# Attention loops over pairs of batches, with PSUM banks that alternate across the border of two batches

### Which function is being tuned?

```python
# x: (32, 375, 192); 12 heads of 16; keep 262 of 375 tokens per batch
h = take_top(x, scores(layernorm(x)))                    # (32, 262, 192)
n = layernorm(h)
q, k, v = split(n @ w_qkv + b_qkv); q *= 16 ** -0.5
attn = einsum('bhnd,bhmd->bhnm', q, k)
attn = einsum('bhnm,hg->bgnm', attn, w_l) + b_l          # mixing of heads
attn = softmax(attn, axis=-1)
attn = einsum('bhnm,hg->bgnm', attn, w_w) + b_w          # mixing of heads
h = h + einsum('bhnm,bhmd->bnhd', attn, v) @ w_proj + b_proj
h = h + moe(layernorm(h))                                # 8 experts, top 2, silu(x Wg) * (x Wu) Wd
```

### Which lines change?

The loops over batches take two batches a turn, so that each `body` knows as a constant whether its batch is odd. A tile's bank is then `(odd + r) % 2` instead of `r % 2`: with 25 tiles a batch the two banks alternate without a break. The counts that a bank waits for become the plain `b * RT + r - 1`. The offsets into `kT`, which holds two batches, are constants instead of `(b & 1) * 4 * KEEP`. GpSimd's loop is doubled in the same way.

```diff
         def batches(eng, body):
-            body(0, False, True, True)
-            with eng.Fori(1, B - 1) as b:
-                body(b, True, True, True)
-            body(B - 1, True, True, False)
-            body(B, True, False, False)
+            body(0, 0, False, True, True)
+            with eng.Fori(0, (B - 2) // 2) as n:
+                body(2 * n + 1, 1, True, True, True)
+                body(2 * n + 2, 0, True, True, True)
+            body(B - 1, 1, True, True, False)
+            body(B, 0, True, False, False)
...
+        def side(odd, r, lag=0):
+            return (odd + r - lag) % 2
...
-            def exp_out(b, r):
+            def exp_out(b, r, at):
...
-                wait(act, t_psum, b * RT + before(r, P_RING))
-                nc.scalar.activation(prob[0:n, r % P_RING, 0:KEEP], bank[r % 2][0:n, 0:KEEP], ACT.Exp,
+                wait(act, t_psum, b * RT + r - P_RING + 1)
+                nc.scalar.activation(prob[0:n, r % P_RING, 0:KEEP], bank[at][0:n, 0:KEEP], ACT.Exp,
...
-            def scores(b, r):
+            def scores(b, r, odd):
...
-                wait(pe, exp_done, b * RT + before(r, 2))
+                wait(pe, exp_done, b * RT + r - 1)
...
-                    ins = pe.matmul(bank[r % 2][0:n, 0:KEEP], qh[:, q, 128 * r:128 * r + n],
-                                    kT[:, bass.ds((b & 1) * 4 * KEEP + k * KEEP, KEEP)], start=(i == 0), stop=(i == len(products) - 1))
+                    ins = pe.matmul(bank[side(odd, r)][0:n, 0:KEEP], qh[:, q, 128 * r:128 * r + n],
+                                    kT[:, (4 * odd + k) * KEEP:(4 * odd + k + 1) * KEEP], start=(i == 0), stop=(i == len(products) - 1))
...
-            def turn(b, r):
+            def turn(b, r, at):
...
-                wait(pe, p_lo_ready, b * RT + before(r, 2))
+                wait(pe, p_lo_ready, b * RT + r - 1)
                 for t in range(3):
-                    ins = pe.transpose(bank[2 + r % 2][0:TILE, 128 * t:128 * t + n], prob[0:n, r % P_RING, TILE * t:TILE * t + TILE], ident[0:n, 0:n])
+                    ins = pe.transpose(bank[2 + at][0:TILE, 128 * t:128 * t + n], prob[0:n, r % P_RING, TILE * t:TILE * t + TILE], ident[0:n, 0:n])
...
-                        scores(b, r)
+                        scores(b, r, odd)
                     for bb, q in lagging(b, r, LAG_T, prev, this):
-                        turn(bb, q)
+                        turn(bb, q, side(odd, r, LAG_T))
```

More of the change, by code:

```diff
@@ L58, in last_head @@
     return (128 * r + rows_of(r) - 1) // KEEP
[L61 to L65, removed]
 HEAD_PARTS = [(h, 0, h * D) for h in range(CA // D)] + \
@@ L330, in wait @@
                 eng.wait_ge(signal, value)
+        assert B % 2 == 0 and RT % 2 == 1
         def batches(eng, body):
-            body(0, False, True, True)
-            with eng.Fori(1, B - 1) as b:
-                body(b, True, True, True)
-            body(B - 1, True, True, False)
-            body(B, True, False, False)
-        def batches_ahead(eng, body):
[L342 to L347, removed]
+            body(0, 0, False, True, True)
[4 more added lines that the diff above has]
+            body(B, 0, True, False, False)
+        def batches_ahead(eng, body):
+            body(0, 0, False, True, True, True)
+            with eng.Fori(0, (B - 4) // 2) as n:
+                body(2 * n + 1, 1, True, True, True, True)
+                body(2 * n + 2, 0, True, True, True, True)
+            body(B - 3, 1, True, True, True, True)
+            body(B - 2, 0, True, True, True, False)
+            body(B - 1, 1, True, True, False, False)
+            body(B, 0, True, False, False, False)
         def w_blocks(j):
@@ L449, in _, with body @@
             load_x(1)
-            def body(b, prev, this, nxt, nxt2):
+            def body(b, odd, prev, this, nxt, nxt2):
                 if nxt2:
@@ L592, in q_scaled, with k_again @@
                 pool.wait_ge(q_full_ready, 2 * k + 2)
[L594 to L598, removed]
+            def k_again(b, odd):
+                wait_apart(pool, kT_hi, b + 1, pool_passed)
+                par = odd * 4 * KEEP
+                pool.tensor_copy(kT[0:CB, par + 3 * KEEP:par + 4 * KEEP], kT[0:CB, par + 2 * KEEP:par + 3 * KEEP]).then_inc(kT_again, 1)
                 pool.wait_ge(kT_again, b + 1)
@@ L645, in body @@
                     q_scaled(b + 1, 0)
-                    k_again(b + 1)
+                    k_again(b + 1, 1 - odd)
                     q_scaled(b + 1, 1)
@@ L671, in _ @@
                 if g == 0:
-                    k_again(0)
+                    k_again(0, 0)
             batches_ahead(pool, body)
@@ L764, in q_out, with k_out @@
                 ins.then_inc(qs_ready, 1)
-            def k_out(b):
+            def k_out(b, odd):
                 act.wait_ge(k_psum, b + 1)
                 for j in range(2):
-                    ins = nc.scalar.activation(kT[:, bass.ds((b & 1) * 4 * KEEP + 2 * j * KEEP, KEEP)], bank[6 + j][:, 0:KEEP],
+                    ins = nc.scalar.activation(kT[:, odd * 4 * KEEP + 2 * j * KEEP:odd * 4 * KEEP + (2 * j + 1) * KEEP], bank[6 + j][:, 0:KEEP],
                                                ACT.Identity, bias=bqk[:, 2 + j:3 + j])
@@ L792, in q_hi, with p_hi_out @@
                 nc.scalar.activation(qh[:, 2 * j, g * GW:(g + 1) * GW], q_full[:, g % 2, j, :], ACT.Copy).then_inc(qh_hi, 1)
-            def exp_out(b, r):
+            def exp_out(b, r, at):
                 n = rows_of(r)
                 act.wait_ge(max_done, b * RT + r + 1)
-                wait(act, t_psum, b * RT + before(r, P_RING))
-                nc.scalar.activation(prob[0:n, r % P_RING, 0:KEEP], bank[r % 2][0:n, 0:KEEP], ACT.Exp,
+                wait(act, t_psum, b * RT + r - P_RING + 1)
+                nc.scalar.activation(prob[0:n, r % P_RING, 0:KEEP], bank[at][0:n, 0:KEEP], ACT.Exp,
                                      bias=nmax[0:n, r:r + 1], accum_out=zsum[0:n, r:r + 1]).then_inc(exp_done, 1)
-            def p_hi_out(b, r):
+            def p_hi_out(b, r, at):
                 n = rows_of(r)
@@ L805, in p_hi_out @@
                 nc.scalar.activation(p_hi[:, :, 128 * r:128 * r + n],
-                                     bank[2 + r % 2][0:TILE, 0:384].rearrange("p (t q) -> p t q", t=3)[:, :, 0:n],
+                                     bank[2 + at][0:TILE, 0:384].rearrange("p (t q) -> p t q", t=3)[:, :, 0:n],
                                      ACT.Copy).then_inc(p_hi_ready, 1)
@@ L822, in soft2, with body @@
                 nc.scalar.activation(ed[:], dl[:], ACT.Exp).then_inc(ed_ready, 1)
-            def body(b, prev, this, nxt):
+            def body(b, odd, prev, this, nxt):
                 for r in range(RT):
@@ L830, in body @@
                     if nxt and r == KK + 1:
-                        k_out(b + 1)
+                        k_out(b + 1, 1 - odd)
                     if prev and r == N2T + 1:
@@ L836, in body @@
                     for bb, q in lagging(b, r, LAG_T, prev, this):
-                        p_hi_out(bb, q)
+                        p_hi_out(bb, q, side(odd, r, LAG_T))
                     if this:
-                        exp_out(b, r)
+                        exp_out(b, r, side(odd, r))
                     for bb, q in lagging(b, r, 1, prev, this):
@@ L859, in _ @@
             q_out(0)
-            k_out(0)
+            k_out(0, 0)
             for row in BL_ROWS:
@@ L1256, in q_lo, with k_lo @@
                                   ALU.subtract).then_inc(qh_lo, 1)
-            def k_lo(b):
+            def k_lo(b, odd):
                 dve.wait_ge(kT_hi, b + 1)
-                par = (b & 1) * 4 * KEEP
+                par = odd * 4 * KEEP
                 for j, rows, to, hi in ((0, slice(0, CA), 1, 0), (1, slice(CB, CA), 2, 2)):
-                    ins = dve.scalar_tensor_tensor(out=kT[rows, bass.ds(par + to * KEEP, KEEP)], in0=bank[6 + j][rows, 0:KEEP],
+                    ins = dve.scalar_tensor_tensor(out=kT[rows, par + to * KEEP:par + (to + 1) * KEEP], in0=bank[6 + j][rows, 0:KEEP],
                                                    scalar=bqk[rows, 2 + j:3 + j],
-                                                   in1=kT[rows, bass.ds(par + hi * KEEP, KEEP)].bitcast(F32),
+                                                   in1=kT[rows, par + hi * KEEP:par + (hi + 1) * KEEP].bitcast(F32),
                                                    op0=ALU.add, op1=ALU.subtract)
@@ L1280, in vb_out, with row_max @@
                 dve.tensor_tensor(vb[0:CB, 1:2], bank[6][0:CB, 1:2], bw[0:CB, 1:2], ALU.mult).then_inc(vb_ready, 1)
-            def row_max(b, r):
+            def row_max(b, r, at):
                 n = rows_of(r)
                 dve.wait_ge(s_psum, b * RT + r + 1)
-                dve.tensor_reduce(nmax[0:n, r:r + 1], bank[r % 2][0:n, 0:KEEP], AX.X, ALU.max, negate=True).then_inc(max_done, 1)
```

(19 more changed lines are left out.)

### What did one profiled run look like?

One profiled execution on the slowest core, in us unless ns is written; L12 is line 12 of the kernel. 1 busy time (PEld: TensorE's weight loads), 2 busy tenths in 40 slices (PEclk: granted clock), 3 DMA queues, 4 the chain that ended last, 5 costly groups with the idle time before them and its releaser, 6 DMA issues.

```text
span 3191.4 us, 75342 instructions
## 1 busy us (share of the span) xinstructions
PE 2715.4 (85%) x20560; PEld 2659.2 (83%) x20561; DVE 2050.6 (64%) x6460; ACT 1753.3 (55%) x4642; POOL 1703.5 (53%) x1842
## 2 busy tenths in 40 slices
PE   0122999999999999999999999993199999999998
PEld 0112999999999999999999999993199999999998
DVE  6773888888888888878888878874322222222222
ACT  0123877777777777777777777772333333333333
POOL 1476466665656656656666666542044444444444
PEclk9999999999999999999999999996599999999999
DMA  3321000000000000000000000003422222222222
GB/s 104 73 66 30 12 14 13 18 14 14 17 14 14 19 12 19 14 11 19 14 14 17 14 14 17 11 17 104 127 36 38 35 37 35 37 35 37 36 36 31
DMA packets 130269, 98.73 MB, mean 31 GB/s; under 512 B 54189, under 2 KB 119370, under 8 KB 130106
## 3 DMA queue, kind: packets, MB, share of 16 engines
q0 software_dynamic: 42032, 41.71, 7.9%
q1 hardware_dynamic: 88202, 56.62, 6.7%
HBM read 58.94 MB, written 39.05 MB: 31 GB/s over the span
## 4 chain that ended last, share of the span: by engine, by line
PE 68%; DVE 12%; issue 7%; POOL 5%; DMA 3%; SPq 3%; ACT 1%; DVEq 1%; POOLq 0%; ACTq 0%
PE bank L1113 15%; PE bank L1003 15%; PE bank L980 12%; PE bank L1128 8%; PE bank L989 5%; PE bank L1121 3%; SPq L399 3%; POOL xs L542 2%; PE bank L950 2%; DVE p_lo L1296 2%; PE bank L1013 2%; DVE oT L1309 2%; DVE qh L1255 2%; PE bank L959 1%; POOL who L635 1%
## 5 line engine op out<-in xcount | busy, mean ns | idle before, releaser
L1003 PE MATMUL bank<-p_hi,vs 88*128 88x262 f32 x3456 | 676.8, 305 | 34.5 <-DVE oT L1309 26.1
L980 PE MATMUL bank<-kT,qh 128*128 (+1 forms) x4000 | 650.5, 293 | 60.6 <-ACT prob L798 54.8
L980 PEld LDWEIGHTS bank<-kT,qh 128*128 128x128 f32 x4000 | 545.7, 189 | 68.1 <-issue 67.2
L805 ACT ACTIVATE p_hi<-bank 88x384 fp32r<-88x384 f32 (+1 forms) x800 | 381.5, 477 | 338.2 <-PE bank L989 333.7
L1003 PEld LDWEIGHTS bank<-p_hi,vs 88*128 88x128 f32 x3456 | 494.5, 191 | 54.3 <-issue 41.8
L1285 DVE TENSOR_REDUCE nmax<-bank 128x1 f32<-128x262 f32 (+1 forms) x800 | 339.6, 425 | 209.3 <-PE bank L980 182.8
L1507 DVE TENSOR_TENSOR stage<-stage,bank 128x384 f32<-128x384 f32 x276 | 153.0, 554 | 477.3 <-ACT stage L891 362.4
L798 ACT ACTIVATE prob<-bank,nmax 128x262 f32<-128x262 f32 (+1 forms) x800 | 378.9, 474 | 132.1 <-DVE nmax L1285 126.0
L891 ACT ACTIVATE stage<-bank 128x384 f32<-128x384 f32 x276 | 135.4, 491 | 562.4 <-PE bank L1113 555.9
L1296 DVE TENSOR_TENSOR p_lo<-bank,p_hi 88x384 fp32r<-88x384 f32 (+1 forms) x800 | 430.9, 539 | 3.7 <-ACT p_hi L805 3.6
L1003 PE MATMUL bank<-p_lo,vs 88*128 88x262 f32 x2304 | 407.4, 285 | 0.0
(11 more groups left out here) (190 smaller groups left out, 4962.2 us busy)
## 6 DMA issues: line engine op xcount, KB each, us to landing
xe<-x SPq DMA_DIRECT2D x32, 281.2 KB
wd<-WdT SPq DMA_DIRECT2D x1, 4608.0 KB, 16.9
x_in<-xs SPq DMA_DIRECT2D x32, 133.4 KB
x_res<-xs SPq DMA_DIRECT2D x32, 132.0 KB
out<-hres SPq DMA_DIRECT2D x32, 132.0 KB
n_rows<-n SPq DMA_DIRECT2D x32, 132.0 KB
who<-who_out,slot_u POOLq DMA_INDIRECT x192, 3.3
stage<-WgT SPq DMA_DIRECT2D x8, 384.0 KB, 3.6
```

What stands on the lines that cost most here:

```text
L805: nc.scalar.activation(p_hi[:, :, 128 * r:128 * r + n], bank[2 + r % 2][0:TILE, 0:384].rearrange("p (t q) -> p t q", t=3)[:, :, 0:n], ACT. ...
L980: ins = pe.matmul(bank[r % 2][0:n, 0:KEEP], qh[:, q, 128 * r:128 * r + n], kT[:, bass.ds((b & 1) * 4 * KEEP + k * KEEP, KEEP)], start=(i = ...
L1003: ins = pe.matmul(bank[4 + j][:, 0:KEEP], vs[:, t, part], p[:, t, at], start=(n == 0 and t == 0), stop=(n == len(products) - 1 and t == 2))
```

### What were the times without the change?

| what | value |
|---|---|
| median of 3 runs | 3195.49 us (3194.9 to 3196.26) |
| the profiled execution | 3193.17 us, span 3191.4 us |
| TensorE (matmul) busy | 2715.4 us, 85% |
| VectorE busy | 2050.6 us, 64% |
| ScalarE busy | 1753.3 us, 55% |
| GpSimd busy | 1703.5 us, 53% |
| attention stage, about | 300 to 2170 us of the span |
| mean granted TensorE clock | 0.976 |

### What was predicted before the run?

TensorE was taken to set the pace in the attention stage. Keeping about 0.9 to 1.0 us at each of 30 borders saves 27 to 30 us, giving 3167 us, 8 times in 10 between 3149 and 3187.

### Faster or slower?

The edit cost 2.8% of the run time.

The changed kernel takes 3284.80 us (median of 4 runs, 3272.94 to 3288.10), the kernel before 3195.19 us beside it: a ratio of 1.0275, 95% interval 1.0249 to 1.0301. The profiled execution took 3284.24 us with a span of 3282.5 us. The change made the kernel 2.8% slower.

The account below looks back on a forecast made before the run.

Parts of the forecast that it names:

- there are half as many jumps; I count nothing for either: Loops over batches: fixed kT offsets remove a few register instructions and jumps halve; neither got a term in the sum.
- The strongest way to a slower end: Loop-back jump and doubled body's start exposed at the border, about 2 us for each of 15 turns; about 3225 us; slower 0.08.
- The border wait: Tile 0's scores wait for tile 24's exponential on bank 0: thirty waits, 46.1 us, 1.54 us each, should vanish.
- What of it would be given back: At each border some 0.6 of 1.54 us becomes TensorE waiting for VectorE's accumulation; about 0.9 to 1.0 us kept.
- the alternating banks of the transposes and the fixed offsets into the keys: Attention stage: transposes' banks had no wait worth a row, kT offsets save a few register instructions; nothing counted for either.

### Why was the prediction wrong?

The prediction was 3167 us, 3149 to 3187, with a chance of 0.83 for faster. The kernel took 3284.8 us, 2.8% more than before.

- **The main cause.** Two batches a turn make the loops of TensorE (991 to 1968 instructions in the program, 1031 to 2048 in the trace) and VectorE (274 to 533 in the program) too long to stay in their instruction memories, so at each of 14 jumps back the next instructions must be fetched. TensorE stops twice there, 3.0 and 2.0 us in the profile at one jump, 74.9 us in all, and in each stop the queue of its instructions carries one packet. With the pairs kept and the old banks put back the kernel was just as slow (3283.6 us against 3202.4 before); with TensorE alone back to single batches 48 us of the loss remained, and with VectorE single too 6 us. With the batches written out and no loop the loss was gone (3179.4 us against 3202.4).
- **The step that failed: "there are half as many jumps; I count nothing for either".** The forecast gave the jumps no term in its sum, neither for their number nor for the longer body behind them. In the kernel before the loop stayed in memory: the queue of TensorE's instructions carried 14 packets in the whole execution, and 158 in the changed kernel. The number to look at was not that of the jumps but the length of the loop, and doubling it was the change's main effect.
- **The strongest way to a slower end named the right place with the wrong cause, size and chance.** It spoke of a jump and a start of a longer body that had been hidden under the border wait and come into the open, at 2 us for each of 15 turns and 3225 us, as part of a slower case at 0.08. But with the border wait taken away under loops over single batches no stop was left at a jump; it was the fetch, and not the uncovering. Measured were 74.9 us over 14 jumps, 5.35 us each, and a second term that it left out: at such a stop TensorE's granted clock fell to 0.50 for 7 to 10 us, and the same 20560 matmuls were busy for 42.0 us longer.
- **The border wait: right.** The first scores of a batch waited for the exponential of the tile just before them, which has the same bank; the forecast had this wait vanish with alternating banks. It cost 46.1 us and vanished; inside a turn the scores of the next batch follow at once.
- **What of it would be given back: half right.** Forecast was 0.6 us of the 1.54 at each border, lost to VectorE's late accumulation, and 27 to 30 us kept. With the wait taken away by putting the scores of a batch's last tile in another free bank, under loops over single batches, the accumulation took back 9.2 us in all, about 0.3 a border. The forecast had TensorE free from about 1233.2 us at the border that it read, where the rows have 1233.39 (1232.86 + 0.53), which alone made its 0.6 too large by about 0.2. But a wait that the forecast didn't name, for GpSimd's part of v, took 12.0 us, and the matmuls were busy for 9.4 us longer. Kept were 20.6 us, between the medians on that chip.
- **That the alternating banks of the transposes and the fixed offsets into the keys bring nothing**, as forecast, was not tested by itself; no row speaks against it.

The Trainium skill ("Runtime: NRT & Kernel Launch", section "Instruction fetch mechanics") names the mechanism, a taken branch out of the current window of two blocks that waits for a fetch. The packets on TensorE's instruction queue (14 before, 158 after) agree with the fetch; TensorE's window was wider here, for the loop before, four packets long, was not fetched anew.

### What carries over to other kernels?

Before a loop's body is doubled, count the instructions of a turn on each engine, a matmul with its weight load as two (the trace has some more, 1031 where this count gives 991), and look at the page's instruction queues: packets that grow with the number of turns mean that a loop is fetched anew at each jump. If a stop at a border is to go, look first for a change that leaves the body as long as it is; here one tile's scores in another free bank did it (3181.9 us against 3202.4), and writing everything out did as well (3179.4 us). Here two engines had such a stop at the same place, only the longer showed in the trace, and repairing it uncovered the other (48 us).

### What did the runs show of the hardware that was not expected?

- A loop of TensorE with 1480 instructions a turn (about 1560 in the trace) stayed in its memory and one with 1968 (2048 in the trace) was fetched anew, ten packets of 16.4 KB a turn, of which only the first two made it stop; for VectorE 273 stayed and 533 did not, with a stop of 2.9 to 3.1 us. ScalarE's loop of 333 was fetched anew too, and no engine was seen to wait for it. The bounds between were not tried.
- Straight code made TensorE stop nowhere: 129 packets for it in the written-out kernel, and no stop without a releaser. Nor did a jump in a loop that stays: with the border wait taken away under loops over single batches, no such stop was left at any of them.
- Two stops of TensorE of 5 us together at the jump were followed by about 6 us more of matmuls at the lower granted clock (0.50), and the clock fell at all 14 jumps; behind the stops of some 1.54 us at the 30 borders of the kernel before it fell at four, for about 3 us.
- The profile put part of VectorE's stops at jumps down to TensorE, whose scores had ended 2.9 us before; a wait that ends long after its named releaser is to be read with care.
